# Transposing DMAs for the second batch, a halved path product and reordered engine lists in a fused attention and tree-FFN layer

## What was changed

The tree nodes are laid out anew: inner nodes stay in one chunk, and each leaf is put in the other chunk at the column of its parent (64 to 127 for right children, 0 to 63 for left ones), so one path product of 128 columns answers for the inner nodes, and VectorE derives the leaf masks from it and the decision bits. Tiles 16 to 31 (the second sequence) get xn^T by a transposing DMA from SBUF, issued by SP, instead of TensorE transposes and a ScalarE copy. In the streaming loop the feature map's addition and the layer norm of tile t+2 come ahead of the V projection. The wk loads no longer wait for the first x tile; two of the first four x tiles are issued by ScalarE; the constants are loaded after the first streamed x tiles. Tile 4's transposes come between the V projections of the first four tiles. `kb_ops` and `bd_ops` of the second sequence come at p == 0. The last output tile is computed, added and stored by halves of 512 columns.

```diff
+def _chunk_col(node):
+    if node >= NINT:
+        up, right = (node - 1) // 2, node % 2 == 0
+        return 1, up - 63 + (0 if right else 64)
+    return 0, node - 63 if node >= 63 else 64 + node
...
+    s_on = s_bv.bitcast(BF16)
...
     def load_first(t):
-        d = Y.dma_start(out=f_x[t], in_=x_d[128 * t:128 * (t + 1), :])
+        q = "Y" if t % 2 == 0 else "S"
+        d = em.eng[q].dma_start(out=f_x[t], in_=x_d[128 * t:128 * (t + 1), :])
...
-    for dst, src in ((s_path, path_d), (s_thr, thr_d), (s_bcol, bcol_d)):
-        ev_c = load_c(dst, src)
-
     ev_wk, ev_wv = [], []
-    em.wait("G", x_at[0][2])
...
     for s in range(NF, NF + 3):
         load_x(s)
+    for dst, src in ((s_path, path_d), (s_thr, thr_d), (s_bcol, bcol_d)):
+        ev_c = load_c(dst, src)
...
         if t >= NF:
             x_free[i] = e
+            if t >= TPB:
+                dma_xnt(t)
             load_x(t + 3)
...
+    def dma_xnt(t):
+        g, q = t // 4, t % 4
+        em.wait("Y", xn_ev[t])
+        i = Y.dma_start_transpose(
+            out=s_xnt[g].rearrange("p (c j) -> p c j", c=8)[:, :, 128 * q:128 * (q + 1)],
+            in_=s_xn[t % 2])
+        xnt_ev[t] = xn_free[t % 2] = em.sig(i, f"sxt{t % 2}", 16)
...
     def c_mm(p, ev_dec):
-        wait_slot(3)
-        em.wait("T", ev_dec)
-        for ab in range(2):
-            i = T.matmul(pp[3][:, 512 * ab:512 * (ab + 1)], s_path[:, 128 * ab:128 * (ab + 1)],
-                         s_dec[p % 2], start=True, stop=True)
+        em.wait("T", bank_free[6], ev_dec)
+        i = T.matmul(pp[3][:, 0:512], s_path, s_dec[p % 2], start=True, stop=True)
...
     def c_mask(p, ev, ev_silu):
-        em.wait("V", ev, ev_silu)
-        for ab in range(2):
-            m = s_msk[:, 1024 * p + 512 * ab:1024 * p + 512 * (ab + 1)]
-            e = em.sig(V.scalar_tensor_tensor(m, pp[3][:, 512 * ab:512 * (ab + 1)],
-                                              s_thr[:, ab:ab + 1], m,
-                                              ALU.is_ge, ALU.mult), "sv")
-        free_slot(3, e)
+        dec = s_dec[p % 2]
+        em.wait("V", ev, on_free[0])
+        e = em.sig(V.tensor_scalar(s_on[:, 0:512], pp[3][:, 0:512], s_thr[:, 0:1], None,
+                                   ALU.is_ge), "sv")
+        bank_free[6] = e
+        em.wait("V", e)
+        e = em.sig(V.tensor_tensor(s_on[0:64, 512:1024], s_on[0:64, 0:512], dec[0:64, :],
+                                   ALU.mult), "sv")
+        em.wait("V", e)
+        e = em.sig(V.tensor_tensor(s_on[64:128, 512:1024], s_on[0:64, 0:512],
+                                   s_on[0:64, 512:1024], ALU.subtract), "sv")
+        em.wait("V", e, ev_silu)
+        m = s_msk[:, 1024 * p:1024 * (p + 1)]
+        e = em.sig(V.tensor_tensor(m, m, s_on, ALU.mult), "sv")
+        on_free[0] = e
...
+    def o_last(i_, t, s, mask_ev):
+        x, xi, ev_x = x_at[NT + t]
+        for half in range(2):
+            c = slice(512 * half, 512 * (half + 1))
+            o_attn(i_, s, (half,))
+            e = o_ffn(i_, s, mask_ev, (half,))
+            em.wait("V", e, ev_x)
+            e = em.sig(V.tensor_tensor(x[:, c], pp[s][:, c], x[:, c], ALU.add), "sv")
+            em.wait("Y", e)
+            em.sig(Y.dma_start(out=y_d[128 * t:128 * (t + 1), c], in_=x[:, c]), f"so{xi}", 16)
...
-    for t in range(NF):
-        stage_vcopy(t, t, proj(t, t, s_wv, ev_wv, hi))
     for t in (NF, NF + 1):
         ln_stats(t)
         ln_apply(t)
-    transpose_xn(NF, 4)
+    em.wait("V", ev_c)
+    ev_bq1 = em.sig(V.tensor_scalar(s_bq1, s_bcol[:, 0:8], 1.0, None, ALU.add), "sv")
+    for t in range(NF):
+        stage_vcopy(t, t, proj(t, t, s_wv, ev_wv, hi))
+        if t == 1:
+            transpose_xn(NF, 0)
...
+        if t + 1 < TPB:
+            transpose_xn(t + 1, 4)
+        ev_e = phik_add(t, 0, ev_k)
         r = t - TPB - 4
         if 0 <= r < 8:
             m_half(0, r, 0, 5, ev_bdt)
-        if t + 1 < NT:
-            transpose_xn(t + 1, 4)
+        if t + 2 < NT:
+            ln_stats(t + 2)
+        phik_max(t, ev_e)
+        if t + 2 < NT:
+            ln_apply(t + 2)
         ev_v = proj(t, 1, s_wv, ev_wv, range(8))
+        stage_vcopy(t, 1, ev_v)
         if 0 <= r < 8:
             m_half(0, r, 1, 5, ev_bdt)
-        phik_max(t, phik_add(t, 0, ev_k))
-        stage_vcopy(t, 1, ev_v)
-        if t + 2 < NT:
-            ln_stats(t + 2)
-            ln_apply(t + 2)
```

More of the change, by code:

```diff
@@ L28 @@
 SET_SILU = "silu_and_others"
+def _chunk_col(node):
[3 more added lines that the diff above has]
+    return 0, node - 63 if node >= 63 else 64 + node
 def _path_tables():
[L32 to L35, removed]
+    path = np.zeros((128, 128), dtype=np.float32)
+    thr = np.full((128, 1), -0.5, dtype=np.float32)
+    for node in range(NINT):
+        col = _chunk_col(node)[1]
         n = node
@@ L40, in _path_tables @@
             right = n == 2 * up + 2
-            path[up, ab, col] = 1.0 if right else -1.0
+            path[_chunk_col(up)[1], col] = 1.0 if right else -1.0
             rights += int(right)
             n = up
-        thr[col, ab] = rights - 0.5
-    return path.reshape(128, 256), thr
+        thr[col, 0] = rights - 0.5
+    return path, thr
 class Em:
@@ L117, in build_nc @@
     s_ident = sb("s_ident", 128, BF16)
-    s_path = sb("s_path", 256, BF16)
+    s_path = sb("s_path", 128, BF16)
     s_kb = [sb(f"s_kb{b}", 1024, BF16) for b in range(NB)]
     s_bv = sb("s_bv", 512, F32)
-    s_thr = sb("s_thr", 2, F32)
+    s_thr = sb("s_thr", 1, F32)
     s_bcol = sb("s_bcol", 24, F32)
@@ L154, in build_nc @@
     names = ["sc", "sbk", "sbv", "swq", "swo", "swin", "swout", "st", "sv", "ss", "sg", "sid"]
-    names += [f"sf{i}" for i in range(NF)]
+    names += [f"sf{i}" for i in range(NF)] + ["sxt0", "sxt1"]
     names += [f"sx{i}" for i in range(3)] + [f"so{i}" for i in range(3)]
@@ L539, in c_mm, with o_attn @@
         return e
+    on_free = [None]
     def c_mask(p, ev, ev_silu):
-        em.wait("V", ev, ev_silu)
-        for ab in range(2):
-            m = s_msk[:, 1024 * p + 512 * ab:1024 * p + 512 * (ab + 1)]
-            e = em.sig(V.scalar_tensor_tensor(m, pp[3][:, 512 * ab:512 * (ab + 1)],
-                                              s_thr[:, ab:ab + 1], m,
-                                              ALU.is_ge, ALU.mult), "sv")
-        free_slot(3, e)
+        dec = s_dec[p % 2]
[13 more added lines that the diff above has]
+        on_free[0] = e
         return e
-    def o_attn(i_, s):
+    def o_attn(i_, s, halves=(0, 1)):
         wait_slot(s)
@@ L554, in o_attn @@
             em.wait("T", qn_ev[j], m_ev[j])
-            for half in range(2):
+            for half in halves:
                 i = T.matmul(pp[s][:, 512 * half:512 * (half + 1)],
@@ L560, in o_attn, with o_ffn @@
         return em.sig(i, "st")
-    def o_ffn(i_, s, mask_ev):
+    def o_ffn(i_, s, mask_ev, halves=(0, 1)):
         em.wait("T", ev_wout)
@@ L590, in build_nc @@
     ev_bk1 = em.sig(V.tensor_scalar(s_bk1, s_bk1, 1.0, None, ALU.add), "sv")
-    em.wait("V", ev_c)
-    ev_bq1 = em.sig(V.tensor_scalar(s_bq1, s_bcol[:, 0:8], 1.0, None, ALU.add), "sv")
     lo, hi = range(0, 4), range(4, 8)
@@ L690, in build_nc @@
                     n_mul(3, ev3)
+                    if first_g:
+                        ev_kb[1] = kb_ops(1, ev_kvs, ev_zero)
+                        em.wait("V", rn_free[1])
+                        ev_bd = bd_ops(1)
+                        on_free[0] = ev_bd
                     S.preload_act_table_set(SET_SILU)
@@ L696, in build_nc @@
                     mask_ev[p - 1] = c_mask(p - 1, ce, silu[p - 1])
[L697 to L700, removed]
                 if build_m:
@@ L710, in build_nc @@
                 s = take()
+                if t == NT - 1:
+                    o_last(i_, t, s, mask_ev)
+                    continue
                 ev_attn = o_attn(i_, s)
@@ L730, in _prepare @@
     bcol[:, 0:8] = f["L0_attn_bq"].reshape(8, 128).T
[L731 to L738, removed]
+    for node in range(NNODES):
+        ab, col = _chunk_col(node)
+        rows = np.arange(PAR) * NNODES + node
+        wint[:, :, 128 * ab + col] = win[rows].T
+        woutt[:, 128 * ab + col] = wout[:, rows].T
+        bcol[col, 8 + ab:24:2] = bin_[rows]
     woutt[0, 127] = f["L0_attn_bo"]
```

## The computation

```python
xn = layernorm(x)                               # x: (16, 2048, 1024) f32
q, k, v = (xn @ W.T + b for W, b in qkv)        # 16 heads of 64
q, k = where(q > 0, q + 1, exp(q)), where(k > 0, k + 1, exp(k))
kv, k_sum = k^T v, k.sum(tokens)                # per sequence and head
attn = (q @ kv) / maximum(q . k_sum, 1e-6)
logits = xn @ W_in.T + b_in                     # 8 trees of 255 nodes (127 inner, 128 leaves)
# in each tree: walk from the root, right where logits > 0, over 7 levels;
# dmap is 1 on the 8 visited nodes and 0 elsewhere
ffn = (silu(logits) * dmap) @ W_out.T
y = x + attn @ Wo.T + bo + ffn
```

## Where the time went without the edit

| | before |
|---|---|
| median of 3 runs | 1026.17 us (1025.16 to 1026.48) |
| profiled execution, time | 1025.25 us |
| profiled execution, span of the slowest core | 1024.0 us (cores 1020.7 to 1024.0) |
| PE busy | 975.1 us, 95% |
| DVE busy | 435.4 us, 43% |
| ACT busy | 345.5 us, 34% |
| PE on the chain that ended last | 91% |
| mean granted clock, 60 to 80 us | 0.87 |
| mean granted clock, 160 to 240 us | 0.97 |
| DMA share, 80 to 120 us | 1.05 |
| last addition on DVE | 1.22 us, starts at 1019.96 |

### Its profile

How to read it: one execution, slowest core, us unless ns; L and a number is a source line. 1 busy time by engine, 2 the same in 40 slices (tenths; PEclk the granted TensorE clock), 3 DMA queues, 4 the chain that set the end, 5 groups by cost and what they waited for, 6 DMA issues and landing times.

```text
span 1024.0 us, 13108 instructions; the slowest of 8 cores (1020.7 to 1024.0 us)
## 1 busy us (share of the span) xinstructions
PE 975.1 (95%) x5104; PEld 448.0 (44%) x5104; DVE 435.4 (43%) x600; ACT 345.5 (34%) x466; POOL 18.2 (2%) x29
## 2 busy tenths in 40 slices
PE   2979999888799999999999999999999999999998
PEld 0434444433344444444444444444444444444443
DVE  3435656633456613630651462164136316504621
ACT  1334445434446402620630351075025106303510
POOL 3010000000001000000000000000000000000000
PEclk9989999999999999999999999999999999999999
DMA  9739932121118222002102201440220121022011
GB/s 189 154 77 196 206 99 82 43 63 42 42 63 119 46 72 94 0 25 100 41 1 83 83 1 42 111 95 1 83 83 1 36 88 42 1 83 83 1 42 62
DMA packets 23291, 70.94 MB, mean 69 GB/s; under 512 B 2368, under 2 KB 2496, under 8 KB 23232
## 3 DMA queue, kind: packets, MB, share of 16 engines
q1 hardware_dynamic: 14560, 51.20, 15.0%
q0 software_dynamic: 8528, 18.88, 11.7%
q10 hardware_dynamic: 144, 0.03, 0.0%
HBM read 72.20 MB, written 16.78 MB: 87 GB/s over the span
## 4 chain that ended last, share of the span: by engine, by line
PE 91%; DVE 2%; issue 2%; DMA 2%; ACT 2%; POOL 0%; DVEq 0%; ACTq 0%; POOLq 0%
PE p L567 22%; PE p L503 21%; PE p L310 20%; PE p L453 11%; PE p L556 11%; PE p L535 3%; PE p L281 2%; DMA s_kvw<-wkt 1%; PE p L473 1%; ACT s_phi L327 1%; PE p L358 1%; DVE s_xn L266 1%; DVE s_st L249 1%; DMA s_wq<-x 1%; DVE s_st L250 1%
## 5 line engine op out<-in xcount | busy, mean ns | idle before, releaser
L310 PE MATMUL p<-s_kvw,s_xnt 128*128 128x512 bf16 x1024 | 237.0, 389 | 9.5 <-DMA s_kvw<-wkt 6.3
L503 PE MATMUL p<-s_xnt,s_win 128*128 128x512 bf16 x1024 | 231.4, 379 | 0.4 <-ACT s_wo L428 0.4
L567 PE MATMUL p<-s_kvw,s_msk 128*128 128x512 bf16 x1024 | 226.2, 379 | 0.0
L310 PEld LDWEIGHTS p<-s_kvw,s_xnt 128*128 128x128 bf16 x1024 | 100.4, 100 | 131.1 <-issue 22.8
L458 ACT ACTIVATE s_phi<-p,s_bcol 128x512 bf16<-128x512 f32 x64 | 43.7, 683 | 326.7 <-PE p L453 326.7
L503 PEld LDWEIGHTS p<-s_xnt,s_win 128*128 128x128 bf16 x1024 | 100.1, 98 | 121.4 <-issue 0.8
L567 PEld LDWEIGHTS p<-s_kvw,s_msk 128*128 128x128 bf16 x1024 | 100.2, 98 | 120.8
L576 DVE TENSOR_TENSOR s_x<-p,s_x 128x1024 f32<-128x1024 f32 x32 | 39.2, 1225 | 263.2 <-PE p L567 263.2
L545 DVE SCALAR_TENSOR_TENSOR s_msk<-p,s_thr,s_msk 128x512 bf16<-128x512 f32 x128 | 90.2, 746 | 89.8 <-PE p L535 81.5
L556 PE MATMUL p<-s_wo,s_phi 128*128 128x512 bf16 x512 | 115.7, 379 | 0.0
L453 PE MATMUL p<-s_xnt,s_wq 128*128 128x512 bf16 x512 | 114.6, 379 | 0.0
(11 more groups left out here) (70 smaller groups left out, 443.2 us busy)
## 6 DMA issues: line engine op xcount, KB each, us to landing
s_x<-x SPq DMA_DIRECT2D x60, 512.0 KB, 3.6
y<-s_x SPq DMA_DIRECT2D x32, 512.0 KB, 2.7
s_wo<-wot POOLq DMA_DIRECT2D x2, 2048.0 KB, 20.4
s_win<-wint POOLq DMA_DIRECT2D x1, 4096.0 KB, 64.0
s_kvw<-woutt POOLq DMA_DIRECT2D x1, 4096.0 KB, 30.3
s_wq<-x SPq DMA_DIRECT2D x4, 512.0 KB, 7.8
s_kvw<-wkt POOLq DMA_DIRECT2D x8, 256.0 KB, 14.8
s_kvw<-wvt POOLq DMA_DIRECT2D x8, 256.0 KB, 25.6
```

The costliest lines, as they stand in the source:

```text
L310: i = T.matmul(pp[s][:, 512 * half:512 * (half + 1)], s_xnt[g][:, 512 * c + 128 * q:512 * c + 128 * (q + 1)], s_w[:, 1024 * c + 512 * half ...
L503: i = T.matmul(pp[s][:, 512 * ab:512 * (ab + 1)], s_win[:, 2048 * c + c0:2048 * c + c0 + 128], s_xnt[G_][:, 512 * c:512 * (c + 1)], start= ...
L567: i = T.matmul(pp[s][:, 512 * half:512 * (half + 1)], s_msk[:, 512 * n + 128 * i_:512 * n + 128 * (i_ + 1)], s_wout[:, 1024 * n + 512 * ha ...
```

## Timing with the edit

Run time went down by 5.0%.

The changed kernel takes 973.95 us where the kernel before takes 1025.69 us beside it: a ratio of 0.9497, with a 95% interval of 0.9478 to 0.9515, about 51.7 us less. (These are medians; an execution in which one half of the chip ran at a lower clock, here one of the changed kernel's four, is left out of every time and ratio in this text, and with it the median is 974.25 us.)

The account below looks back on a forecast made before the run. Outside the first 60 us the kernel before was taken as bound by TensorE. Gains of 13.8 + 7.2 + 22 + 5 + 1.8 = 49.8 us, with 2 us kept back, gave 978 us, range 966 to 1000 us.

Parts of the forecast that it names:

- TensorE work removed: On TensorE, 64 of 128 path matmuls go (13.8 us) and 16 tiles' transposes leave (7.2 us).
- Waits closed: TensorE waits for xn of streamed tiles (20.4 us) and an xn^T copy (3.2 us); 22 us counted as closed.
- The lower clock: Matmuls that ran at a reduced clock behind the gaps on TensorE; 5 us to be gained.
- VectorE's longer mask: Mask grows from two instructions to four; VectorE needs about 3 us a step, below TensorE's 3.67 us, so nothing lost.
- The transposing DMA: For tiles 16 to 31, the DMA has about 8 us from xn to its use.
- The rival by which it would take 14 us a tile: Slow transposing DMA, 14 us instead of a tile's 8 us, adds 96 us: 1074 us; chance of any slowdown 0.07.
- Issuing wk earlier: Earlier wk loads give 1 us at most, since the DMA queues are already busy there.
- The halved last tile: At the kernel's end, halving the last addition (1.22 us) and its store gives about 0.8 us.
- The reserve of 2 us for new waits: 2 us of the summed gain kept back for new small waits, place not named.

## Review

### Why the prediction was right

The main cause of the gain is that TensorE no longer waits for the layer norm of a coming tile in the streaming loop (tiles 4 to 31), and what did that is the new order of the calls. Of the 51.1 us by which the span shrank, 30.3 us lie in the loop: 17.6 us were eight waits of the transposes for xn, the normalized tile, in the stretch with the M products (the small ones that fold K^T V into Wo), 0.9 us a wait for an M product's operand, 3.3 us two groups of 16 matmuls that ran at the lower clock behind such waits, and 7.2 us the TensorE transposes of 16 tiles. The remaining 1.3 us go with the waits: each costs some 0.15 us more than the idle time shown, which is counted from the modelled end of the last matmul. With only the TensorE transposes put back the loop had no wait and took 7.15 us more, so the other 23.15 us are the order's. With the old order put back as well it took 28.6 us more than in the changed kernel on six cores and 32.0 us more on the slowest, and the 17.6 us of waits were back to the tenth. Which of the calls moved would be enough by itself was not tried.

**TensorE work removed: right.** The prediction took 13.8 us for 64 path matmuls and 7.2 us for the transposes of 16 tiles. With the full path product and the old mask put back alone, the part of the kernel from the first Q projection on took 13.9 us more (987.7 us in all); with the TensorE transposes put back alone, the loop took 7.15 us more (981.1 us).

**Waits closed: right in size, incomplete in mechanism.** The prediction counted 22 us closed, all by the new order. The traces show 17.6 + 0.9 us in the loop and 5.1 - 1.0 = 4.1 us in front of tile 4, 22.6 us. (With the layer norm of tiles 4 and 5 put back behind the V projections of the first four tiles, and tile 4's transposes behind those, the kernel took 981.2 us and the first stage 8.0 us more, of which some 6.5 us are the gap and the slow matmuls behind it.) The order is enough: with it, and with TensorE transposes, no wait is left in the loop. But the transposing DMA alone does about half of it too, which the prediction didn't say: xn^T by DMA is wanted one V projection later than a TensorE transpose would read xn, so with the old order and the DMAs the loop had 9.9 us of waits and was 12.45 us longer than in the changed kernel, where with the old order and TensorE transposes it had 18.6 us of waits and was 32.0 us longer (slowest cores). Once the order is new, the DMA is worth the 7.15 us of the instructions and nothing else.

**The lower clock: right, and a little under-sized.** 5 us were predicted for matmuls at the lower clock behind the gaps. 3.3 us are found in the loop, and 2.6 us behind the gap in front of tile 4, where 16 matmuls took 6.23 us and not 3.62: 5.9 us. In the loop the size hangs on luck: two slow groups on five cores and three on the other three, 1.7 us each, behind waits that all look alike. With those layer norms and transposes put back alone, 16 matmuls took 5.47 us behind a gap of 5.2 us.

**VectorE's longer mask: right.** The four mask instructions and the decision take 3.02 us a tree (3 us were predicted) in a step of 3.67 us; run without a pause, with the waits of one for the other, they need 3.23 us. The products of two bf16 tensors do run at twice the rate: 692 ns for 128x1024 bf16, where an f32 product in SBUF of half as many elements, 128x512, takes 691 ns too. The Trainium skill, "VectorE: DVE Perf Modes", section "The perf-mode tier table", gives `tensor_tensor` this factor of two for bf16 in SBUF; the rows agree.

**The transposing DMA: right.** It lands 3.1 us after its issue, inside the 7.3 us from xn to its use (about 8 us were named). The rival by which it would take 14 us a tile, for 1074 us, did not come. The margin hangs on the order, though: with the old order the DMA's 3.0 to 3.5 us were exposed as waits of about 2 us in every second tile.

**Issuing wk earlier: not seen.** The prediction gave it 1 us at most. The long row of matmuls behind wk and the first tiles begins at 29.21 us on the slowest core now and at 29.77 us before, but over the eight cores its start runs from 26.0 to 29.2 us now and from 25.3 to 29.8 us before, with medians of 27.9 and 28.0 us. So no gain shows beside that scatter. The rows show a trade: the 6.3 us of waits for wk on the slowest core are gone, but the first transposes, which need the first x tile, start at 12.4 to 14.6 us now and at 9.6 to 11.5 us before. The x loads and the constants were reordered with the wk loads, and nothing separates them.

**The rest.** The halved last tile gave 1.04 us (0.8 predicted). The reserve of 2 us for new waits was spent to 1.5 us: a wait of 1.2 us at the second tree, and 0.3 us more in one for ScalarE. The first stands behind `kb_ops` and `bd_ops`, which now come together ahead of the second decision on VectorE (3.1 us). With the old mask it is there too (1.7 us), so the new mask is not its cause; that the placement is, the rows suggest, and no run moved them back.

The terms as measured are 13.8 + 7.2 + 22.6 + 5.9 + 1.0 - 1.5 = 49.0 us, against 51.1 us of the spans and 48 us forecast (978 us for the 973.95 us measured). Of the 2.1 us between them 1.3 us are the waits' cost beyond the idle time shown, 0.6 us the earlier start of the slowest core, within the scatter, and 0.2 us are not assigned. The forecast came so near in part because a term that doesn't show (1 us for wk) stood against terms that were a little small.

### What to carry to other kernels

When one engine is 95% busy, look for the wait that recurs every iteration and walk it backwards through the other engines' lists: here a copy for a later product stood ahead of an exponential on ScalarE, and the next tile's layer norm stood behind that on VectorE, which cost about 2.16 us a tile while the M products ran, with every engine but TensorE at most 43% busy over the span. Two repairs of one wait (call the chain earlier, or let its result be wanted later) don't add up; undo each alone and both together before giving either the credit. Price a gap on TensorE with the matmuls behind it: a gap of 5.1 to 5.2 us came to 7.1 to 7.8 us, and of nine waits of 0.9 to 2.5 us two or three had 1.7 us more behind them. Look at all cores before a difference of 1 or 2 us on the slowest one is explained.

### What the runs showed of the hardware

- A transposing DMA of a 128x1024 bf16 tile from SBUF to SBUF took 3.1 us from issue to landing (3.0 to 5.1) and held the issuing queue for 1.23 us, where the plain load of an x tile issued with it shows 0.57 us. The packets under 512 B rose from 2368 to 19408, by an estimate that puts them all down to the transposes 1065 for each of the 16, and the share of the hardware queue from 15.0 to 18.7% of the span; a price in time of those packets was not isolated.
- Eight TensorE transposes of 128x128 cost 0.447 us a tile in place, 56 ns each, far less than the mean of 220 ns that their rows show.
- A VectorE product of two bf16 operands took 418 ns on 64 partitions of 512, and 692 ns on 128 partitions of 1024. An operation of two f32 tensors (in `bd_ops`) took 687 ns on 64 partitions of 512 and 691 ns on 128 partitions of 512: the time follows the elements per partition, not the partitions used.
- The granted clock fell to 0.5 behind two or three of nine waits of 0.9 to 2.5 us in the loop of the kernel before, and 16 matmuls then took 5.3 us instead of 3.62; behind the other waits, most of them of the same 2.16 us, it stayed at 1.00. In one execution it was 0.86 from 40 to 45 us on the slowest core with TensorE busy, and 112 matmuls took 0.8 us more; it fell there on all four cores of that die and on none of the other.
- The first eight transposes of each kernel took 1.01 us and eight in the loop 0.61 us, though the profile gives a granted clock of 1.00 for both stretches: at the very start of the span the granted clock shown doesn't account for the pace.
